# A gated attention and routing block on one core: the row maxima's transfers issued earlier, and the top two of all tokens worked out in two groups

## The chip, the cores and the metric

The kernel runs on one core of a Trainium2 chip. Its engines work side by side and meet at semaphores: TensorE (PE in the profile) does the matrix products and transposes, VectorE (DVE) and ScalarE (ACT) read its results from PSUM, GpSimd (POOL) helps, and SyncE (SP) issues nearly all transfers. The metric is the device time of one execution in microseconds.

## The reference

The block adds a gated cross attention and a gated mixture of experts to x, 32 sequences of 256 tokens with 256 values:

```
x = x + tanh(g_xattn) * attention(layernorm(x), ctx, ctx)      # 16 heads of 16, softmax over 256 keys
h = layernorm(x)                                               # 8192 tokens
probs = softmax(h @ router_w.T)                                # 8 experts
topw, topi = top_k(probs, 2);  topw = topw / (topw.sum() + 1e-6)
# each expert takes at most 1280 tokens, those of largest weight
x = x + tanh(g_ffn) * sum over the two experts of topw * (silu(h@wg) * (h@wu)) @ wd
```

## The kernel before

There are two stages, `attention` and `experts`, with a barrier of all engines between them. This case lies in the first.

`attention` is a pipeline over the 32 batches, written out by hand. Each engine runs the same `step(i)` for i from -1 to 36 in its own program order; `run` writes out steps -1 to 8 and 30 to 36 and loops over the 21 between, three to a turn. In step i each engine works on several batches: projections and their split into f16 parts for batch i, scores for i-1 (`LAG_B`), scores with the row maxima taken off, exponentials and the product with V for i-2 (`LAG_C`), the softmax sums for i-3, the output projection, the residual x1 and its statistics for i-4 (`LAG_D`), and for i-5 (`LAG_E`) the second layernorm (zr, L838), its transposes, the router product (L623) and the routing. A step goes over eight pairs of heads, t = 0 to 7: for each, TensorE makes scores into ps_s (L536) and into ps_k (L551), VectorE takes maxima of the first (L825) and ScalarE exponentials of the second (L695).

The maxima go a long way. TensorE transposes them (L574), ScalarE copies them to mrow (L667), and SyncE moves them as extra rows into qa (`max_to_rows`, L296, two transfers for each half of the heads), so that the product at L551 of the next step subtracts them. TensorE's first product of a step, key_scores(0), waits for the first half's transfers (m_stack[0]).

The softmax sums also go by memory: u to rsum (L353), rsum to den (L373), VectorE's reciprocal rec (L874), rec to rinv (L391), and rinv, spread over 128 partitions, to rb (L404), which waits for rinv to have landed (rec_out). GpSimd multiplies uc by rb into an (L464), for the output projection (L632).

The order of SyncE's list in a step is xt, cT, the second half's maxima of batch i-2, qh four times, out, rows, rsum, uc eight times, ql twice, den, kh four times, kl twice, and then what this case is about: rinv, the first half's maxima, rb, xr.

The routing of batch i-5 is done on VectorE in two pieces. `logits_top` (t = 5) takes the eight largest of the 8 logits of each token from PSUM with their indices; ScalarE takes exponentials and their sum (L722); `weights` (t = 6) works out the two weights, writes them behind the 256 values of each row of zr, so that one transfer writes rows of 264 (L346, a step later), and fills wsel, from which the second stage finds each expert's threshold. After the last step SyncE writes the last batch's rows (L421) and waits for them. The second stage begins with wsel going out to wflat (L1068).

Of the kernel before, what the change touches and what calls it, by code (L numbers as in the profile page):

```python
# [19 lines left out]
P = 128  # L20
# [12 lines left out]
K = 2  # L33
# [28 lines left out]
STACK = 16 * 3 * KC  # L62

# [34 lines left out]

def head_of(s):

    return s // 2 + HM * (s % 2)
# [7 lines left out]
def attention(nc, dram, wsel, ident, raw):  # L109
# [4 lines left out]
    with ExitStack() as es:  # L114
# [24 lines left out]
        iota_e = sb("iota_e", [P, E])  # L139
# [41 lines left out]
        zr = [sb(f"zr{n}", [P, TC, ROW]) for n in range(NBUF)]  # L181
        z2T = sb("z2T", [P, KC, S])
        top = sb("top", [P, TC, 8])
        tix = sb("tix", [P, TC, 8], U32)
        tif = sb("tif", [P, TC, K])
        ntop = sb("ntop", [P, TC])
        ex = sb("ex", [P, TC, 8])
        esum = sb("esum", [P, TC])
        dn0 = sb("dn0", [P, TC])
        dn = sb("dn", [P, TC])  # L190
        w12 = sb("w12", [P, TC, K])
        oh = sb("oh", [P, K, TC, E])
        ow = sb("ow", [P, K, TC, E])
        hit = sb("hit", [P, TC, E])
# [57 lines left out]
        top_done = sem("top_done")  # L252
        tif_done = sem("tif_done")
        ntop_done = sem("ntop_done")
        ex_done = sem("ex_done")
        dn0_done = sem("dn0_done")
        dn_done = sem("dn_done")
        w1_done = sem("w1_done")
        w2_done = sem("w2_done")
        oh_done = sem("oh_done")  # L260
        ow_done = sem("ow_done")
        hit_done = sem("hit_done")
        wt_done = sem("wt_done")
        wsel_done = sem("wsel_done")
# [17 lines left out]
        def _(sp):  # L282
# [22 lines left out]
            def step(i, r, turn):  # L305
# [34 lines left out]
                if active(i, LAG_E + 1):  # L340

                    b = i - LAG_E - 1
                    rr, _ = lagged(r, turn, LAG_E + 1)
# [30 lines left out]
                if active(i, 0):  # L374

                    sp.wait_ge(kh_done, i + 1)
                    alone(sp)
                    stack(ka[r], 0, kh, k_stack)
                    stack(ka[r], 1, kh, k_stack)
                    sp.wait_ge(kl_done, i + 1)  # L380
                    alone(sp)
                    stack(ka[r], 2, kl, k_stack)
                if active(i, LAG_C + 1):
# [8 lines left out]
                if active(i, LAG_B):  # L392

                    rr, _ = lagged(r, turn, LAG_B)
                    sp.wait_ge(x_out, uses(i, X_USES, X_MAX0) + 1)
                    alone(sp)
                    max_to_rows(rr, 0)
# [21 lines left out]
            sp.wait_ge(wt_done, B)  # L419
            alone(sp)  # L420
            sp.dma_start(token_rows(rows, B - 1, ROW), zr[(B - 1) % NBUF][:]).then_inc(rows_out, 16)  # L421
            sp.wait_ge(raw_in0, 48)
            sp.wait_ge(x1_out, 16 * B)
# [3 lines left out]
        def _(pool):  # L427
# [7 lines left out]
            nc.gpsimd.iota(iota_e[:], [[1, E]], base=0, channel_multiplier=0,  # L435
# [218 lines left out]
        def _(act):  # L654
# [4 lines left out]
            def step(i, r, turn):  # L659
# [29 lines left out]
                for t in range(PAIRS_B):  # L689
# [26 lines left out]
                    if t == 6 and active(i, LAG_E):  # L716

                        act.wait_ge(ntop_done, bE + 1)
                        if due(bE):
                            act.wait_ge(w2_done, bE)  # L720
# [3 lines left out]
                        last.then_inc(ex_done, 1)  # L724

            run(act, step)

        @block.vector
        def _(dve):
# [6 lines left out]
            dve.wait_ge(const_pool, POOL_CONSTS)  # L736

# [12 lines left out]
            def step(i, r, turn):  # L750
# [15 lines left out]
                def logits_top(b):  # L766

                    logits = ps_x[:, 0:TC * E].rearrange("p (c e) -> p c e", c=TC)
                    dve.wait_ge(x_mm, uses(i, X_USES, X_ROUTE) + 1)
                    if due(b):  # L770
                        dve.wait_ge(ex_done, b)
                    alone(dve)
                    for c in range(TC):
                        last = nc.vector.max(top[:, c, :], logits[:, c, :])
                    last.then_inc(top_done, 1)
                    dve.wait_ge(top_done, b + 1)
                    alone(dve)
                    for c in range(TC):
                        last = nc.vector.max_index(tix[:, c, :], top[:, c, :], logits[:, c, :])
                    last.then_inc(x_out, 1)  # L780
                    nc.vector.tensor_scalar(ntop[:], top[:, :, 0], -1.0, None, ALU.mult).then_inc(ntop_done, 1)
                    dve.wait_ge(x_out, uses(i, X_USES, X_ROUTE) + 1)
                    nc.vector.tensor_copy(tif[:], tix[:, :, 0:K]).then_inc(tif_done, 1)
                    dve.wait_ge(tif_done, b + 1)
                    for k in range(K):
                        last = nc.vector.tensor_tensor(oh[:, k, :, :], wide(iota_e[:], TC),
                                                       tif[:, :, k:k + 1].to_broadcast([P, TC, E]), ALU.is_equal)
                    last.then_inc(oh_done, 1)

                def weights(b):  # L790

                    dve.wait_ge(ex_done, b + 1)
                    nc.vector.scalar_tensor_tensor(out=dn0[:], in0=esum[:], scalar=1e-6, in1=ex[:, :, 1],
                                                   op0=ALU.mult, op1=ALU.add).then_inc(dn0_done, 1)
                    dve.wait_ge(dn0_done, b + 1)
                    nc.vector.tensor_scalar(dn[:], dn0[:], 1.0, None, ALU.add).then_inc(dn_done, 1)
                    dve.wait_ge(dn_done, b + 1)
                    nc.vector.reciprocal(w12[:, :, 0], dn[:]).then_inc(w1_done, 1)
                    dve.wait_ge(w1_done, b + 1)
                    nc.vector.tensor_tensor(w12[:, :, 1], ex[:, :, 1], w12[:, :, 0], ALU.mult).then_inc(w2_done, 1)  # L800
                    dve.wait_ge(oh_done, b + 1)
                    nc.vector.tensor_tensor(hit[:], oh[:, 0], oh[:, 1], ALU.add).then_inc(hit_done, 1)
                    dve.wait_ge(w2_done, b + 1)
                    for k in range(K):
                        last = nc.vector.tensor_tensor(ow[:, k, :, :], oh[:, k, :, :],
                                                       w12[:, :, k:k + 1].to_broadcast([P, TC, E]), ALU.mult)
# [10 lines left out]
                for t in range(PAIRS_B):  # L817
# [40 lines left out]
                    if t == 5 and active(i, LAG_E):  # L858
                        logits_top(bE)
# [15 lines left out]
                    if t == 6 and active(i, LAG_E):  # L875
                        weights(bE)
# [724 lines left out]
```

## Time and profile before

| | |
|---|---|
| median of 3 runs | 1604.19 us (1598.98 to 1605.3) |
| the profiled execution's own time | 1598.62 us |
| its span, first to last instruction | 1596.8 us |
| TensorE, VectorE, ScalarE, GpSimd busy | 1345.4, 1060.5, 657.4, 452.7 us |
| granted TensorE clock, mean | 0.924 |
| first stage | 0 to 829.9 us |
| loop over steps 9 to 29 | 228 to 722 us |
| expert products | from 913 us |

The profile comes from one execution. Its views used here are: busy time of the engines in stretches of time; groups of instructions by line with the idle time ahead of them and what ended it; instructions in order of time; the list of a queue's waits; and the transfers' time from issue to landing. A transfer's row in order of time is SyncE's time of issue, not that of the data. SyncE's issues aren't counted as busy time.

### The profile page before, as it was taken

What the parts mean: (1) busy time and instruction counts of PE and PEld (TensorE: products, weight loads), DVE (VectorE), ACT (ScalarE), POOL (GpSimd) and SP (SyncE); (2) the same over time, 40 slices, a digit from 0 to 9 for tenths busy, and PEclk for the clock granted to TensorE, in tenths of its full rate; (3) what the DMA queues carried; (4) which work ended last, traced back from release to release, by engine and by line L of the source; (5) the groups of instructions that cost most, each with busy time, mean ns of one, the idle gap of its engine ahead of it and who ended that gap; (6) DMA issues with size and microseconds to landing.
All of it is one profiled execution on the core that took longest, in us unless ns stands there. A gap on an engine that the chain in (4) does not pass through costs nothing. (4 is left out here: it accounts for less than half of the span.)

```text
span 1596.8 us, 34442 instructions
## 1 busy us (share of the span) xinstructions
PE 1345.4 (84%) x12245; PEld 997.3 (62%) x12245; DVE 1060.5 (66%) x2233; ACT 657.4 (41%) x1092; POOL 452.7 (28%) x451
## 2 busy tenths in 40 slices
PE   3888988988988988896731399999999999999995
PEld 2445544555545545553420188989898889898885
DVE  2767877888888878786438675747575566665432
ACT  1555555555555555554420033334343343333321
POOL 4122322322332232232110122333333333233322
PEclk9999999999999999998755599999999999999998
DMA  3233443443443333333332022332323232322121
GB/s 105 71 112 91 125 124 91 122 126 98 118 124 112 108 120 116 102 118 94 111 107 79 18 74 58 78 71 58 91 54 87 63 83 60 86 32 38 31 31 20
DMA packets 158160, 136.02 MB, mean 85 GB/s; under 512 B 28000, under 2 KB 147168, under 8 KB 158048
## 3 DMA queue, kind: packets, MB, share of 16 engines
q1 hardware_dynamic: 142688, 113.19, 24.0%
q0 software_dynamic: 15360, 21.31, 8.2%
q8 instruction: 74, 1.21, 0.3%
q14 instruction: 38, 0.31, 0.1%
HBM read 71.64 MB, written 28.97 MB: 63 GB/s over the span
## 5 line engine op out<-in xcount | busy, mean ns | idle before, releaser
L825 DVE TENSOR_REDUCE mx<-ps_s 128x4 f32<-128x1024 f32 x256 | 312.6, 1221 | 114.4 <-PE ps_s L536 111.0
L695 ACT ACTIVATE pT<-ps_k 128x1024 f32<-128x1024 f32 x256 | 261.7, 1022 | 239.3 <-PE ps_k L551 239.1
L1523 DVE SCALAR_TENSOR_TENSOR hs<-ps_u,sg 128x512 f32<-128x512 f32 x160 | 109.7, 689 | 260.5 <-ACT sg L1335 260.5
L1335 ACT ACTIVATE sg<-ps_g 128x512 f32<-128x512 f32 x160 | 95.5, 597 | 402.1 <-PE ps_u L1246 402.1
L1152 POOL DMA_INDIRECT out_rows<-y,sidx x80 | 135.4, 1693 | 419.5 <-DVE y L1509 187.3
L551 PE MATMUL ps_k<-qa,ka 49*128 49x256 f16 x1024 | 106.8, 289 | 100.9 <-DMA qa<-mrow 88.4
L1246 PE MATMUL ps_g<-zh,wh 128*128 128x256 f16 x640 | 174.9, 273 | 5.0 <-issue 2.0
L1260 PE MATMUL ps_y<-wh,hh 128*128 128x256 f16 x640 | 174.5, 273 | 2.8 <-DVE hl L1500 2.8
L1246 PE MATMUL ps_g<-zh,wl 128*128 128x256 f16 x640 | 175.0, 273 | 0.0
L1246 PE MATMUL ps_g<-zl,wh 128*128 128x256 f16 x640 | 174.9, 273 | 0.0
L1246 PE MATMUL ps_u<-zh,wh 128*128 128x256 f16 x640 | 174.6, 273 | 0.0
L1246 PE MATMUL ps_u<-zl,wh 128*128 128x256 f16 x640 | 174.5, 273 | 0.0
L1246 PE MATMUL ps_u<-zh,wl 128*128 128x256 f16 x640 | 174.5, 273 | 0.0
L1260 PE MATMUL ps_y<-wl,hh 128*128 128x256 f16 x640 | 174.4, 273 | 0.0
L1260 PE MATMUL ps_y<-wh,hl 128*128 128x256 f16 x640 | 174.4, 273 | 0.0
L565 PE MATMUL ps_v<-pT,va 128*32 128x256 f32 x2048 | 155.5, 426 | 1.1 <-ACT pT L695 1.1
L551 PEld LDWEIGHTS ps_k<-qa,ka 49*128 49x128 f16 x1024 | 29.8, 96 | 193.1 <-issue 79.6
L1136 POOL DMA_INDIRECT got<-rows,gidx x80 | 89.2, 1115 | 114.0 <-DVE sidx L1471 74.9
L493 POOL TENSOR_TENSOR ve<-mv,eps_sb 128x2 f32<-128x2 f32 x32 | 6.2, 194 | 387.5 <-DVE mv L885 387.5
L536 PE MATMUL ps_s<-ka,qa 48*128 48x256 f16 x1024 | 105.7, 286 | 7.8 <-DVE mx L825 7.6
L1500 DVE TENSOR_TENSOR hl<-hs,hh 128x512 f16<-128x512 f32 x160 | 109.5, 684 | 2.2
L1324 ACT CAST hh<-hs 128x512 f16<-128x512 f32 x160 | 98.1, 613 | 20.9 <-DVE hs L1523 20.8
(162 smaller groups left out, 2509.6 us busy)
## 6 DMA issues: line engine op xcount, KB each, us to landing
rows<-zr SPq DMA_DIRECT2D x32, 264.0 KB, 2.2
xt<-in_x SPq DMA_DIRECT2D x32, 256.0 KB, 3.9
cT<-in_ctx SPq DMA_DIRECT2D x32, 256.0 KB, 4.1
qa<-qh SPq DMA_DIRECT2D x128, 64.0 KB, 2.6
ka<-kh SPq DMA_DIRECT2D x128, 64.0 KB, 2.6
uc<-u SPq DMA_DIRECT2D x256, 32.0 KB, 2.0
rb<-rinv SPq DMA_DIRECT2D x32, 256.0 KB
xr<-in_x SPq DMA_DIRECT2D x32, 256.0 KB, 3.6
```

Source lines behind the costliest of these rows:

```text
L536: last = nc.tensor.matmul(ps_s[:, a * 512 + c * S:a * 512 + (c + 1) * S], qa[rB][lo:lo + KROWS, t, c * P:(c + 1) * P], ka[rB][lo:lo + KROW ...
L551: last = nc.tensor.matmul(ps_k[:, a * 512 + c * S:a * 512 + (c + 1) * S], ka[rC][lo:lo + KROWS + 1, t, c * P:(c + 1) * P], qa[rC][lo:lo + ...
L565: last = nc.tensor.matmul(ps_v[g // 2][32 * j:32 * j + 32, (g % 2) * S:(g % 2 + 1) * S], va[:, rr, c, head_of(s), :], pT[:, (s // 2) % NPT ...
L695: nc.scalar.activation(pT[:, t % NPT, :, :, :].rearrange("p a c q -> p (a c q)"), ps_k[:], ACT.Exp, scale=SM_SCALE / M_SCALE).then_inc(p_d ...
L825: nc.vector.tensor_reduce(mx[:, t // 4, :, :, t % 4].rearrange("p c a -> p a c"), ps_s[:].rearrange("p (a c k) -> p a c k", a=KC, c=TC), A ...
L1152: nc.gpsimd.indirect_dma_start(out=out_rows, out_offset=bass.IndirectOffsetOnAxis(ap=sidx[ep][:, t:t + 1], axis=0), in_=y[par][:, c, :], i ...
L1246: last = nc.tensor.matmul(bank[:, h * CS:(h + 1) * CS], w[:, a:a + P], zz[:, c, :], start=(k == 0), stop=(k == len(terms) - 1))
L1260: last = nc.tensor.matmul(ps_y[par][:, c * D:(c + 1) * D], hx[:, f, c * P:(c + 1) * P], w[:, a:a + D], start=(k == 0), stop=(k == len(term ...
L1324: nc.scalar.copy(hh[par][:, 2 * m:2 * m + 2, :], hs[m % 2][:]).then_inc(hh_done, 1)
L1335: nc.scalar.activation(sg[m % 2][:], ps_g[m % 2][:].rearrange("p (c q) -> p c q", c=2), ACT.Silu, scale=1.0 / (Z_SCALE * W_SCALE)).then_in ...
L1500: nc.vector.tensor_tensor(hl[par][:, 2 * m:2 * m + 2, :], hs[m % 2][:], hh[par][:, 2 * m:2 * m + 2, :], ALU.subtract).then_inc(hl_done, 1)
L1523: nc.vector.scalar_tensor_tensor(out=hs[m % 2][:], in0=ps_u[m % 2][:].rearrange("p (c q) -> p c q", c=2), scalar=H_SCALE / (Z_SCALE * W_SC ...
```

## The change

On SyncE `max_to_rows(rr, 0)` moves ahead of rinv, and the rows transfer (now 256 of the 264 values) moves from the step after the routing to the step of its zr. The routing leaves the steps: ScalarE copies the logits of each batch to `lg`, which holds all 64 tiles of 128 tokens, and `route(g)` works out the top two, the weights, `wts` and wsel for a group of tiles at once, with comparisons and reductions in place of the top-8 instructions: group 0 is tiles 0 to 57, at the end of step 34, group 1 tiles 58 to 63, after the last step. The weights are written to memory in transfers of their own, 8 values to each token's row: group 0's at the end of the first stage, group 1's in the second.

```
+ROUTE_STEP = B + 2
+GROUPS = ((0, TC * (ROUTE_STEP - LAG_E)), (TC * (ROUTE_STEP - LAG_E), T))
+def weight_cols(rows, group):
+    return rows[group[0]:group[1], :, D:ROW].rearrange("t p n -> p t n")
...
 # SyncE
-                if active(i, LAG_E + 1):
-                    sp.wait_ge(wt_done, b + 1)
-                    sp.dma_start(token_rows(rows, b, ROW), zr[rr][:]).then_inc(rows_out, 16)
+                if active(i, LAG_E):
+                    sp.wait_ge(z2_done, b + 1)
+                    sp.dma_start(token_rows(rows, b, D), zr[rr][:]).then_inc(rows_out, 16)
...
                     stack(ka[r], 2, kl, k_stack)
+                if active(i, LAG_B):
+                    sp.wait_ge(x_out, uses(i, X_USES, X_MAX0) + 1)
+                    max_to_rows(rr, 0)
...
                     sp.dma_start(rinv.rearrange("(p n) -> p n", p=P), rec[:]).then_inc(rec_out, 16)
-                if active(i, LAG_B):
-                    sp.wait_ge(x_out, uses(i, X_USES, X_MAX0) + 1)
-                    max_to_rows(rr, 0)
...
             run(sp, step)
-            sp.wait_ge(wt_done, B)
-            sp.dma_start(token_rows(rows, B - 1, ROW), zr[(B - 1) % NBUF][:]).then_inc(rows_out, 16)
+            sp.wait_ge(wt_done, 1)
+            sp.dma_start(weight_cols(rows, GROUPS[0]), wts[:, GROUPS[0][0]:GROUPS[0][1], :]).then_inc(wts_out, 16)
...
 # ScalarE
-                    if t == 6 and active(i, LAG_E):
-                        for c in range(TC):
-                            last = nc.scalar.activation(ex[:, c, :], top[:, c, :], ACT.Exp,
-                                                        bias=ntop[:, c:c + 1], accum_out=esum[:, c:c + 1])
+                    if t == 5 and active(i, LAG_E):
+                        act.wait_ge(x_mm, uses(i, X_USES, X_ROUTE) + 1)
+                        nc.scalar.copy(lg[:, bass.ts(bE, TC), :],
+                                       ps_x[:, 0:TC * E].rearrange("p (c e) -> p c e", c=TC)).then_inc(x_out, 1)
+                if isinstance(i, int) and i == ROUTE_STEP:
+                    route_exps(0)
...
 # VectorE: logits_top and weights go; at the end of step 34 and after the last step:
+            def route(g):
+                nc.vector.tensor_reduce(best[:, 0, lo:hi], lg[:, lo:hi, :], AX_X, ALU.max).then_inc(route_step, 1)
...
+                nc.vector.tensor_tensor(wts[:, lo:hi, :], ow[:, 0, lo:hi, :], ow[:, 1, lo:hi, :], ALU.add).then_inc(wt_done, 1)
...
 # second stage, SyncE, behind the transfer of wall
+            sp.dma_start(weight_cols(dram["rows"], GROUPS[1]), wts[:, GROUPS[1][0]:GROUPS[1][1], :]).then_inc(wts_in, 16)
 # second stage, GpSimd, ahead of the first gather
+            pool.wait_ge(wts_in, 16)
```

SyncE's list at the end of a written-out step, from the last key rows to the next step's first transfer, before:

```order
L303 DMA ka<-kl 16x8x256 [waits kl_done]
L303 DMA ka<-kl 16x8x256
L391 DMA rinv<-rec 128x32 [waits rec_done,rb_in]
L296 DMA qa<-mrow 1x4x256 [waits x_out]
L296 DMA qa<-mrow 1x4x256
L404 DMA rb<-rinv 128x1x512 [waits rec_out]
L411 DMA xr<-in_x 128x2x256 [waits xb_done]
L311 DMA xt<-in_x 128x2x256 [waits z_done]
```

The same place after the change (a line that is new has its own number there):

```order
L308 DMA ka<-kl 16x8x256 [waits kl_done]
L308 DMA ka<-kl 16x8x256
L301 DMA qa<-mrow 1x4x256 [waits x_out]
L301 DMA qa<-mrow 1x4x256
L402 DMA rinv<-rec 128x32 [waits rec_done,rb_in]
L409 DMA rb<-rinv 128x1x512 [waits rec_out]
L416 DMA xr<-in_x 128x2x256 [waits xb_done]
L316 DMA xt<-in_x 128x2x256 [waits z_done]
```

The two maxima transfers stood between rinv and rb, the transfer that waits for rinv's landing; now nothing stands between these two.

VectorE's list from the end of step 34 into step 35 after the change; off is the distance to the largest logit, tied and pick find the first of equal ones:

```order
L906 BN_AGGR mv<-st 128x2
L764 TENSOR_REDUCE best<-lg 128x58 [waits x_out]
L766 TENSOR_TENSOR off<-lg,best 128x464 [waits route_step]
L768 SCALAR_TENSOR_TENSOR tied<-off,descend 128x464 [waits off_done]
...
L807 TENSOR_TENSOR wts<-ow 128x464 [waits route_step]
L810 SCALAR_TENSOR_TENSOR wsel<-hit,wts 128x58x8 [waits wt_done]
L863 TENSOR_SCALAR zr<-x,mv,rs 128x256 [waits rows_out,rs2_done]
L863 TENSOR_SCALAR zr<-x,mv,rs 128x256
L889 SCALAR_TENSOR_TENSOR x<-ps_p,g_tanh,xb 128x512 [waits x1_out,xb_done,p_mm]
```

Before, zr of batch 30 followed mv directly. Now the 21 operations of group 0 stand between the two; the statistics of batch 31 come behind them.

SyncE's list at the end of the first stage and the start of the second, after:

```order
L344 DMA out_rows<-x 128x2x256 [waits x1_done]
L351 DMA rows<-zr 128x2x256 [waits z2_done]
L425 DMA rows<-wts 128x58x8 [waits wt_done]
L123 UNCONDITIONAL_BRANCH [waits x1_out,rows_out,wts_out,raw_in0]
L1088 UNCONDITIONAL_BRANCH [waits barrier_Pool_Activation_PE_DVE_SP_release]
L1093 DMA wflat<-wsel 128x8x64
```

Before, the last transfer here was the rows of batch 31 with their weights, 128x2x264.

## Rows read from the trace of the kernel before

**Rows 1.** Busy time by engine in the loop of steps 9 to 29 (clock, DMA share, GB/s last)

```profile
227.96:722.31 494.35, 428.26 (x3780) 253.03 (x3780) 398.79 (x926) 268.73 (x463) 138.85 (x168) 0.94 0.39 114
```

**Rows 2.** Groups by line, 228 to 722: count | busy, mean ns | idle before, releasers

```profile
L825 DVE TENSOR_REDUCE mx<-ps_s 128x4 f32<-128x1024 f32 x169 | 206.3, 1221 | 60.2 <-PE ps_s L536 57.5
...
L551 PE MATMUL ps_k<-qa,ka 49*128 49x256 f16 x672 | 69.8, 289 | 60.8 <-DMA qa<-mrow 59.2 <-ACT pT L695 1.6
...
L805 DVE TENSOR_TENSOR ow<-oh,w 128x16 f32<-128x16 f32 x42 | 5.5, 172 | 0.0
```

**Rows 3.** SyncE's issues in order of time, one step: start, length

```profile
464.56 1.39 SPq L296 DMA_DIRECT2D qa<-mrow  x2
...
469.00 1.25 SPq L296 DMA_DIRECT2D qa<-mrow  x2
...
487.01 0.45 SPq L391 DMA_DIRECT2D rinv<-rec  x1
487.65 1.39 SPq L296 DMA_DIRECT2D qa<-mrow  x2
489.23 0.65 SPq L404 DMA_DIRECT2D rb<-rinv  x1
```

**Rows 4.** All waits of SyncE, 88 to 228, then 228 to 722: total, times, longest

```profile
SPq L279 <- ACT mrow L667: 2.3, 5, 0.5
SPq L279 <- ACT mrow L667: 0.8, 2, 0.6
```

**Rows 5.** TensorE and ScalarE in the same step, in order of time [idle before]

```profile
467.03 0.48 PE L551 MATMUL ps_k<-qa,ka 49*128 49x256 f16 x4 [3.47 <-DMA qa<-mrow]
...
468.55 0.36 ACT L667 ACTIVATE mrow<-ps_x 8x256 f16<-8x256 f32 x1
...
485.75 1.99 PE L647 MATMUL ps_p<-zT,wq_sb 128*128 128x256 f32 x8 [0.20 <-ACT zT L685]
```

**Rows 6.** rinv: landing times 300 to 700, then SyncE in step 33

```profile
DMA to landing us min/median/max: 1.7/1.8/1.9
788.66 0.34 SPq L391 DMA_DIRECT2D rinv<-rec  x1
790.14 0.67 SPq L404 DMA_DIRECT2D rb<-rinv  x1
```

**Rows 7.** Step 32 into step 33, all engines, in order of time

```profile
763.20 0.36 ACT L667 ACTIVATE mrow<-ps_x 8x256 f16<-8x256 f32 x1
...
769.05 1.02 ACT L695 ACTIVATE pT<-ps_k 128x1024 f32<-128x1024 f32 x1
...
770.49 1.36 SPq L296 DMA_DIRECT2D qa<-mrow  x2
...
772.93 0.61 PE L551 MATMUL ps_k<-qa,ka 49*128 49x256 f16 x4 [3.53 <-DMA qa<-mrow]
```

**Rows 8.** The end of the first stage, in order of time

```profile
805.74 0.25 DVE L885 BATCH_NORM_AGGREGATE mv<-st 128x2 f32<-128x6 f32 x2
...
807.08 0.74 DVE L838 TENSOR_SCALAR zr<-x,mv,rs 128x256 f32<-128x256 f32 x2 [1.09 <-POOL rs L495]
...
817.30 0.74 DVE L880 BATCH_NORM_STATS2 st<-x 128x6 f32<-128x256 f32 x2
...
819.53 0.74 DVE L838 TENSOR_SCALAR zr<-x,mv,rs 128x256 f32<-128x256 f32 x2 [1.09 <-POOL rs L495]
...
824.22 0.25 DVE L774 MAX8 top<-ps_x 128x8 f32<-128x8 f32 x2 [3.96 <-PE ps_x L623]
...
829.87 0.38 SPq L1068 DMA_DIRECT2D wflat<-wsel  x1
```

**Rows 9.** A 512-value operation; the queue's packets, 829 to 833 and whole run

```profile
L1500 DVE TENSOR_TENSOR hl<-hs,hh 128x512 f16<-128x512 f32 x160 | 109.5, 684 | 2.2
q1 hardware_dynamic: 1184, 0.26, 30.6%
q1 hardware_dynamic: 142688, 113.19, 24.0%
```

More of the change, by code:

```diff
@@ L180, in attention @@
         rs2 = sb("rs2", [P, TC])
-        zr = [sb(f"zr{n}", [P, TC, ROW]) for n in range(NBUF)]
+        zr = [sb(f"zr{n}", [P, TC, D]) for n in range(NBUF)]
         z2T = sb("z2T", [P, KC, S])
[L183 to L194, printed above, removed]
+        lg = sb("lg", [P, T, E])
+        best = sb("best", [P, K, T])
+        off = sb("off", [P, K, T, E])
+        tied = sb("tied", [P, K, T, E])
+        pick = sb("pick", [P, K, T])
+        oh = sb("oh", [P, K, T, E])
+        offs2 = sb("offs2", [P, T, E])
+        ex_all = sb("ex_all", [P, T, E])
+        ex2 = sb("ex2", [P, T])
+        esum = sb("esum", [P, T])
+        dn0 = sb("dn0", [P, T])
+        dn = sb("dn", [P, T])
+        w12 = sb("w12", [P, K, T])
+        ow = sb("ow", [P, K, T, E])
+        hit = sb("hit", [P, T, E])
         ps_x = pb("ps_x")
@@ L382, in step @@
                     stack(ka[r], 2, kl, k_stack)
+                if active(i, LAG_B):
+                    rr, _ = lagged(r, turn, LAG_B)
+                    sp.wait_ge(x_out, uses(i, X_USES, X_MAX0) + 1)
+                    alone(sp)
+                    max_to_rows(rr, 0)
                 if active(i, LAG_C + 1):
@@ L764, in normed @@
                     last.then_inc(z_done, 1)
[L766 to L806, printed above, removed]
-                    last.then_inc(ow_done, 1)
-                    dve.wait_ge(ow_done, b + 1)
-                    nc.vector.tensor_tensor(zr[rE][:, :, D:ROW], ow[:, 0], ow[:, 1], ALU.add).then_inc(wt_done, 1)
-                    dve.wait_ge(wt_done, b + 1)
-                    dve.wait_ge(hit_done, b + 1)
-                    nc.vector.scalar_tensor_tensor(out=wsel[:, :, bass.ts(b, TC)].rearrange("p e t -> p t e"),
-                                                   in0=hit[:], scalar=-1.0, in1=zr[rE][:, :, D:ROW],
-                                                   op0=ALU.add, op1=ALU.add).then_inc(wsel_done, 1)
@@ L886, in step @@
                         last.then_inc(mv2_done, 1)
+                if isinstance(i, int) and i == ROUTE_STEP:
+                    route(0)
             run(dve, step)
+            route(1)
 Z_SCALE = 16.0
@@ L913, in load_weights, with experts @@
                  dram[("wg", "wu", "wd")[n]][bass.ds(e, 1)].rearrange("a (c p) f -> p (a c) f", p=P)).then_inc(done, 16)
-def experts(nc, dram, wsel, ident, raw):
+def experts(nc, dram, wsel, wts, ident, raw):
     out_rows, rows = dram["out_rows"], dram["rows_flat"]
@@ L1565, in block_program @@
         raw = es.enter_context(nc.sbuf_tensor("raw", [P, WCOLS], F32))
-        attention(nc, dram, wsel, ident, raw)
-        experts(nc, dram, wsel, ident, raw)
+        wts = es.enter_context(nc.sbuf_tensor("wts", [P, T, E], F32))
+        attention(nc, dram, wsel, wts, ident, raw)
+        experts(nc, dram, wsel, wts, ident, raw)
 _INS = ["x", "ctx_1024", "g_xattn", "g_ffn", "L0_xattn_Wq", "L0_xattn_bq", "L0_xattn_Wk", "L0_xattn_bk",
```

104 lines of the change are left out of this document (76 added, 28 removed).

## The prediction

> **What bounds the kernel now.** I read the stages first. The part before the experts ends at 829.9 us; its loop, [rows 1], holds 21 of the 37 steps in 494 us, 23.5 us a step. TensorE is busy 87% and VectorE 81% of it, so neither is full, and the groups by line say what each lacks: in the loop VectorE's idle time is wait for the scores, 57.5 us, and TensorE's is wait for the row maxima's transfer, 59.2 us in 21 steps, 2.8 us a step [rows 2]. So next came the queue that issues it, SyncE's, in order of time [rows 3]. From the first maxima transfer of one step (464.56) to that of the next (487.65) are 23.09 us. In between stand 16 groups of DMA issues (first 464.56, last 487.01); their lengths add up to 19.96 us, and what is left, 3.1 us, are gaps of 0.04 to 0.3 us, and one longer where a step begins. The list of the queue's own waits has 0.8 us for the whole loop [rows 4]. **So SyncE is full: the step is as long as its issue list.** TensorE starts a step 2.47 us after the maxima are issued (467.03, having stood idle 3.47 us) and was done with the step before at 487.74, 2.4 us before it could start the next [rows 5]. What is queued on SyncE between two of its waits costs nothing elsewhere; what makes SyncE wait lengthens every step.
>
> **The reordered transfers.** Before, the order is: rinv out, two maxima transfers, rb in. rb reads what rinv wrote, so it waits for rinv's landing (rec_out). rinv is issued at 487.01 and rb at 489.23, 2.22 us later [rows 3]; rinv lands after 1.7 to 1.9 us [rows 6], so the wait is met before SyncE comes to it. The two maxima transfers are what covers it. After, they stand ahead of rinv, and rb right behind it: SyncE is free again 0.64 us after rinv's issue (487.01 to 487.65 [rows 3]) and has nothing to do until rinv has landed. How long is that? Below: in the last steps, where no maxima come between, rb goes out 1.48 us after rinv (788.66 to 790.14 [rows 6]), with an empty queue. Above: 1.9 us, the latest landing in the loop, where two transfers of key rows (ka<-kl) went out just ahead of it. In the new order those rows have 1.6 us more to drain, so I take 1.6, nearer the lower row. The stall is 1.6 - 0.64 = 0.95 us a step, 0.84 to 1.26. Behind it wait xr, xt, cT, the other half's maxima, and then the whole list: since SyncE is full, all of it is added to the period. The maxima land 0.64 us earlier against rinv, but TensorE's idle time only moves: it starts each step as early as SyncE lets it, and SyncE's round is longer. That gain comes once, not per step.
>
> The Trainium skill (DMA: Bandwidth & Descriptors, "Anatomy of one DMA") puts a transfer's fixed cost at about 2.0 us, mostly the receipt of the write. The trace is a little below it (1.7 to 1.9, and 1.48 to the next issue). By that figure the stall would be 1.36 us a step and this term 36 us.
>
> Steps 3 to 31 have both, so 29 stalls: 29 x 0.95 = 27.6. Part falls into waits that are there: SyncE waits 2.3 us before the loop and 0.8 in it for ScalarE's copy of the second half's maxima [rows 4], and these go away, since that copy comes 1.6 us sooner against SyncE. **24.5 us, from 21.3 (0.84) to 33.4 (1.26).**
>
> **VectorE's and ScalarE's routing work in the loop** (about 20 short operations of some 0.17 us a step [rows 2], and two Exp on ScalarE) goes. I cost it at 0: VectorE waits 57.5 us for scores in the loop, none of SyncE's waits is on it there, and what it frees becomes more of the same idle time. Cover gone (were SyncE not full), the step could shrink to TensorE's own 20.7 us (467.03 to 487.74 [rows 5]). The new copy of the logits stands on ScalarE behind the copy of u, which waits for a transfer of uc, itself about 1.6 us later now against the step's start; TensorE's next transposes wait for it, at most some 1.5 us, less than the 2.4 us it stands idle at the end: 0. The rows transfer now waits for z2_done of its own step: that work stands at the head of VectorE's step, and SyncE comes there only behind the maxima, four issues of qh and out: 0.
>
> **Step 32.** Here rinv waits for a late reciprocal and the maxima, copied by 763.56, stand behind it until 770.49; TensorE starts step 33 at 772.93 [rows 7]. In the new order they go ahead, and TensorE can start once the last Exp of step 32 is done, 770.07. That is 2.8 us; but the other half's maxima still stand behind rinv and rb and limit what reaches the end. I take -2, from 0 to -2.8.
>
> **Group 0 in the tail.** After step 34's last VectorE work (mv, 805.74 + 0.25 [rows 8]) now stand 21 operations, 17 over 464 values and 4 over 58. A 512-value one takes 684 ns [rows 9], a 16-value one 172 [rows 2], so 464 take 0.63 and, with 0.04 between dependent ones, 0.67: 17 x 0.67 + 4 x 0.25 = 12.4, say 12.8 with the slower reciprocal. Queued behind them: zr of batch 30, for which TensorE's transposes, the router product and the last output projection wait in turn. The start moves up by 1.3 us (the weights of batch 29 no longer stand ahead of it), so zr, 807.08 before, comes at 804.7 + 12.8 - 2 = 815.5, 8.4 late. The weights of batch 30, again 1.3 us ahead of the statistics at 817.30, are gone: 7.1 late from there. The first look at the last logits, 824.22, becomes 831.3; then a copy on ScalarE (0.4 with its handovers) and 21 operations over 48 and 6 values, 17 x 0.245 + 4 x 0.21 = 5.0: VectorE ends at 836.7. The stage ended at 829.87 with the last rows' landing [rows 8].
>
> **The weights' own transfer.** 58 tiles x 128 rows = 7424 runs of 32 bytes, 464 per DMA engine, issued once zr of batch 31 is done (819.53 + 0.74 + 7.1 = 827.4) and its rows are issued, 828.1, and the stage waits for it. No row has such a store. Bounds: below, the time is covered by VectorE (836.7). The nearest row is the store of wsel with runs of 256 bytes: 30.6% of 16 engines in 4 us over 1184 packets is 16.5 ns each [rows 9], so 1.4 + 464 x 0.0165 = 9.1 us, landing at 837.2. Above, the mean packet of the queue over the run, 24.0% x 16 x 1596.8 / 142688 = 43 ns: 21.4 us, 849.5. I take 837.4: **the tail is 7.5 us longer, from 6.8 to 19.7** (group 1's transfer, 768 runs, is waited for by GpSimd much later: 0).
>
> By the figure of about 10.5 ns a packet in the Trainium skill (DMA: Bandwidth & Descriptors, "Bandwidth") it would take 1.4 + 4.9 us and be covered.
>
> **Sum.** 24.5 + 7.5 = 32.0. The profiled execution took 1598.6 us (span 1596.8), so 1630.6. The median of the three runs, 1604.2, is 5.6 above it; I put the forecast between, at **1633**. A difference of under 0.5%, 8 us, can't be told from no change here.
>
> **The rivals.**
> *SyncE's list is not what sets the step* and the stall falls into slack: then only the tail is left, 1598.6 + 7.5 = 1606, median some 1609, within the bound of no change. For it: gaps could hold short waits that the list doesn't name. Against: the list names nearly none, and TensorE would start the step at once if the maxima came sooner. 12%. The Trainium skill (DMA: Bandwidth & Descriptors, "Issuing engines are not separate DMA queues") calls the time to initiate a DMA usually small against the transfer, which would make this case the likely one; here the 0.64 us issues add up to 86% of the step.
> *Faster:* the step is bound by the round from maxima to TensorE, ScalarE and back to SyncE's second maxima (464.56 to 469.00), and the 0.64 us of earlier issue come off it in 30 steps: -19, with the tail +7.5, some 1589 to 1592. It decides if rinv lands within 0.64 us of issue or the stall lies in a wait already there. For it: TensorE does wait for exactly this transfer. Against: 0.8 us of such waits in 21 steps. 9%.
> *The small runs cost far more than 43 ns* (they go into rows just written): at 80 ns the tail is +37, 1660 and more. Nothing bears it out but the missing row. 8%.
> *The forecast,* 71%: own range 1621 to 1655.
>
> So the range is 1606 to 1655: it takes in the own range and the upper half of the first rival, and leaves out the faster one and the far end. Slower by over 0.5% (above 1612): 0.78; within: 0.13; faster (below 1596): 0.09.
>
> **What would show it.** SyncE's queue in the loop: maxima, rinv, then a wait for rinv of about 1 us a step, 25 us and more in all, and a period of 24.3 us where 23.4 was. The gap from rinv to rb 1.5 to 1.9 us. TensorE's idle time at the step's start longer, not shorter; VectorE's busy time lower by some 90 us and the step none the shorter. TensorE's step 33 starting right behind the last Exp. 12.8 us of wide operations ahead of zr of batch 30, and the stage's end waiting for the weights' transfer by 1 us or less. Wrong would be: a period of 23.4 or less, an empty gap on SyncE of other cause, a transfer of 20 us or more at the end.

## The result and the profile after

The changed kernel takes 1632.3 us (median of 4 runs, 1629.6 to 1634.7) where the kernel before, on the same chip, takes 1603.5. The ratio is 1.018 (95% interval 1.016 to 1.021): **slower by 1.8%, 29 us**, against a forecast of 1633 with a range of 1606 to 1655. The profiled execution took 1629.6 us with a span of 1627.9, against 1598.6 and 1596.8 before.

The loop of steps 9 to 29 first, from one rinv issue to the one 21 steps on: the window, its length, busy time of TensorE, its weight loads, VectorE, ScalarE and GpSimd with counts, then clock, DMA share, GB/s.

```profile
234.05:746.82 512.77, 434.08 (x3780) 255.17 (x3780) 350.20 (x525) 257.87 (x399) 138.82 (x169) 0.93 0.38 109
```

This answers to [rows 1]. The step is 512.77 / 21 = 24.42 us; between the same issues before, 227.40 and 721.75, it was 23.54. VectorE lost 49 us of work in 21 steps, and the step grew by 0.88 us. (In the whole run VectorE's busy time fell from 1060.5 to 1003.5 us.)

Groups by line in the same stretch (count, busy and mean ns, idle time before with its releasers), the counterpart of [rows 2]:

```profile
L850 DVE TENSOR_REDUCE mx<-ps_s 128x4 f32<-128x1024 f32 x168 | 204.8, 1219 | 128.3 <-PE ps_s L541 125.8
L556 PE MATMUL ps_k<-qa,ka 49*128 49x256 f16 x672 | 69.9, 289 | 61.0 <-DMA qa<-mrow 55.6 <-ACT pT L700 5.4
```

VectorE's freed time has turned into waiting for scores, 125.8 us where 57.5 stood. TensorE waits for the maxima as long as ever, 55.6 us (59.2). Its list of waits in the same stretch has the rest (total, times, longest):

```profile
PE ps_x L513 <- ACT lg L724: 15.4, 18, 1.8
```

The transposes of z now wait behind the new copy of the logits, a wait that the kernel before doesn't have.

SyncE, which sets the step, in order of time (start, length), against [rows 3]:

```profile
478.38 1.39 SPq L301 DMA_DIRECT2D qa<-mrow  x2
479.96 0.34 SPq L402 DMA_DIRECT2D rinv<-rec  x1
481.47 0.67 SPq L409 DMA_DIRECT2D rb<-rinv  x1
...
484.35 1.26 SPq L301 DMA_DIRECT2D qa<-mrow  x2
...
502.38 1.39 SPq L301 DMA_DIRECT2D qa<-mrow  x2
```

and what its waits are, for the loop, then for the whole run (total, times, longest), against [rows 4], with rinv's landing times between 300 and 700 us, against [rows 6]:

```profile
SPq L284 <- DMA rinv<-rec: 20.9, 21, 1.2
SPq L284 <- DMA rinv<-rec: 32.8, 32, 1.2
DMA to landing us min/median/max: 1.4/1.4/1.4
```

A wait that did not exist is now there once a step, 1.0 us each. rb goes out 1.51 us behind rinv (479.96 to 481.47). The reader should also see that rinv now lands in 1.4 us, not 1.8: with the maxima and not the key rows just ahead of it, it lands as fast as in the emptied queue of the last steps.

TensorE's and ScalarE's rows of the same step, against [rows 5]: TensorE starts 2.46 us after the maxima's issue, as before, and has stood idle 2.99 us.

```profile
480.84 0.39 PE L556 MATMUL ps_k<-qa,ka 49*128 49x256 f16 x4 [2.99 <-DMA qa<-mrow]
482.27 0.36 ACT L672 ACTIVATE mrow<-ps_x 8x256 f16<-8x256 f32 x1
```

Steps 32 and 33, against [rows 7], in order of time (raw is an expert's weights, 1 MB):

```profile
771.39 0.61 PE L556 MATMUL ps_k<-qa,ka 49*128 49x256 f16 x4 [5.48 <-DMA qa<-mrow]
...
789.56 0.39 PE L556 MATMUL ps_k<-qa,ka 49*128 49x256 f16 x4 [0.82 <-ACT pT L700]
...
792.09 0.46 SPq L936 DMA_DIRECT2D raw<-in_L_ffn_wg  x1
792.66 1.24 SPq L301 DMA_DIRECT2D qa<-mrow  x2
...
799.69 0.61 PE L556 MATMUL ps_k<-qa,ka 49*128 49x256 f16 x4 [4.21 <-DMA qa<-mrow]
```

Step 32 starts 22.4 us late (749.02 before), step 33 only 16.6 (772.93), directly behind step 32's last exponential; then the fifth key scores of step 33 wait 4.2 us for the other half's maxima, and most of the gain is gone. Before, the fifth key scores of that step came 7.8 us after the same transfers' issue (774.95 to 782.71) and did not have to wait for them.

The end of the stage, against [rows 8], VectorE's and SyncE's rows in order of time:

```profile
825.91 0.25 DVE L906 BATCH_NORM_AGGREGATE mv<-st 128x2 f32<-128x6 f32 x2
826.08 0.60 DVE L764 TENSOR_REDUCE best<-lg 128x58 f32<-128x464 f32 x1
...
830.76 1.54 DVE L780 TENSOR_TENSOR off<-offs,best 128x464 f32<-128x464 f32 x1
832.33 1.58 DVE L783 SCALAR_TENSOR_TENSOR tied<-off,descend 128x464 f32<-128x464 f32 x1
...
839.64 0.72 DVE L863 TENSOR_SCALAR zr<-x,mv,rs 128x256 f32<-128x256 f32 x2
...
848.59 0.75 DVE L901 BATCH_NORM_STATS2 st<-x 128x6 f32<-128x256 f32 x2
...
852.07 0.46 SPq L425 DMA_DIRECT2D rows<-wts  x1
855.58 0.20 DVE L764 TENSOR_REDUCE best<-lg 128x6 f32<-128x48 f32 x1 [4.03 <-ACT lg L724]
...
859.28 0.24 DVE L810 SCALAR_TENSOR_TENSOR wsel<-hit,wts 128x48 f32<-128x48 f32 x1
860.01 0.38 SPq L1093 DMA_DIRECT2D wflat<-wsel  x1
```

zr of batch 30 is 32.6 us late, the statistics of batch 31 31.3, the stage's end 30.1, the span 31.1. VectorE's last operation ends at 859.52 and the stage ends 0.5 us later, so the store of the small runs, issued at 852.07, is just covered. (In the program rows ahead of the prediction the branch named L1088 stands on line 1089.)

### The profile page after: what moved, and what is told of

Its sections match the earlier page's. It is cut to its first block and busy times, and to the rows that moved or that the text cites. A ratio compares the mean times of both kernels' runs of the same rounds, so it can differ in the third digit from the quotient of the medians.

```text
span 1627.9 us, 33648 instructions
## 1 busy us (share of the span) xinstructions
PE 1353.3 (83%) x12245; PEld 1000.7 (61%) x12245; DVE 1003.5 (62%) x1667; ACT 642.9 (39%) x1000; POOL 453.7 (28%) x451
```

## The experiments

Three theories were to be told apart. **T1**, the prediction's: SyncE's list of issues is the step, and a wait put into it is added to the period. **T2**: the list isn't the step; what was lost came with the routing's new place. **T3**: the round from the maxima's issue through TensorE and ScalarE back to SyncE's next maxima is the step, so earlier maxima must help. The step below is the time between the rinv issues of steps 9 and 30, over 21. "Round" is the mean time from the first-half maxima's issue to the second half's, over those steps (12 to 20 of each trace) where TensorE's first product is shown waiting for them; "rest" is the step less the round. Ratios are to the kernel before in runs on the same chip.

| kernel | us | ratio (95%) | step | round | rest | stage end |
|---|---|---|---|---|---|---|
| before | 1600.7 to 1603.5 | | 23.54 | 4.69 | 18.85 | 829.9 |
| changed | 1632.3 | 1.018 (1.016, 1.021) | 24.42 | 6.22 | 18.20 | 860.0 |
| e1 order back | 1611.2 | 1.005 (1.003, 1.007) | 23.52 | 4.71 | 18.81 | 843.2 |
| e2 order alone | 1622.0 | 1.012 (1.009, 1.015) | 24.33 | 6.19 | 18.14 | 852.2 |
| e3 rb late | 1600.9 | 1.000 (0.998, 1.001) | 23.41 | 5.26 | 18.15 | 827.7 |
| e4 loads on ScalarE | 1624.6 | 1.015 (1.012, 1.017) | 24.29 | 5.37 | 18.92 | 851.5 |
| e5 route early | 1620.9 | 1.013 (1.010, 1.016) | 24.32 | | | 848.6 |
| e6 stores on ScalarE | 1567.0 | 0.979 (0.976, 0.981) | 22.28 | 5.29 | 16.99 | 798.1 |
| e7 loads on ScalarE, later | 1587.7 | 0.992 (0.990, 0.993) | 22.90 | 4.48 | 18.42 | 817.6 |
| e8 all | 1546.9 | 0.967 (0.965, 0.969) | 21.59 | 4.67 | 16.92 | 773.8 |
| e9 raw late | 1623.1 | 1.015 (1.013, 1.017) | 24.32 | | | 853.6 |
| e10 xr early | 1540.4 | 0.962 (0.960, 0.963) | 21.40 | 4.37 | 17.03 | 771.9 |

**e1: the changed kernel with the old order of transfers.**

```
                     stack(ka[r], 2, kl, k_stack)
-                if active(i, LAG_B): ... max_to_rows(rr, 0)
                 ... sp.dma_start(rinv..., rec[:])
+                if active(i, LAG_B): ... max_to_rows(rr, 0)
```

> The changed kernel with SyncE's order of before: rinv, the first half's maxima, rb. Theory (SyncE's list sets the step, and the stall behind rinv is the loss in the loop): the loop goes back to 23.4 us a step, SyncE's waits for rinv fall from 32.8 us to about 3, and the time by 22 to 25, to 1608, ratio to before 1.001 to 1.005; the tail stays 7 to 10 us longer than before. Rival (the loss in the loop comes from the routing's new place, the logits copy on ScalarE behind the copy of u): the loop keeps 24.3 us a step and the time stays above 1625.

Measured: 1611.2. The step is that of before, 23.52 against 23.54, though VectorE does no routing in it, and SyncE shows no wait for rinv in the loop. So moving the routing out of the steps is worth nothing there, and what it costs lies outside the loop: the stage ends 13.3 us late in the profiled execution, 2.3 of it already there when the loop ends (724.07 against 721.75), and the kernel takes 8 us more by the ratio.

**e2: the kernel before with the new order alone.**

```
+                if active(i, LAG_B): ... max_to_rows(rr, 0)
                 ... sp.dma_start(rinv..., rec[:])
-                if active(i, LAG_B): ... max_to_rows(rr, 0)
```

> The kernel before with only the first half's maxima moved ahead of rinv; the routing stays in the steps. Theory: the loop goes to 24.3 us a step and the time up by 20 to 25 us, to 1624 to 1628; VectorE's routing work in the step makes no difference. Rival (routing's new place is what costs): no more than 1606. Second rival (TensorE's wait for the maxima sets the step): 19 us faster than before.

Measured: 1622.0, 2 us under the expected range. The swap alone lengthens the step by 0.79 us, and the wait is the one seen in the changed kernel. Wait of SyncE in e2, 228 to 700 us:

```profile
SPq L279 <- DMA rinv<-rec: 18.7, 19, 1.0
```

T2 falls: by the ratios the swap costs 19 us and the routing (e1) 8, which is 27 of the 29.

**e3: the changed kernel, rb issued in the next step behind cT.** The maxima stay early, rinv's landing is covered by xr, xt and cT.

```
                     sp.dma_start(cT[...], token_rows(ctx_t, i + 1, S))
+                if active(i, LAG_D):
+                    sp.wait_ge(rec_out, 16 * (b + 1))
+                    sp.dma_start(rb[...], rinv...)
```

> The changed kernel with rb moved behind the next step's xt and cT: the maxima stay ahead of rinv, and three other transfers, with their gaps 2.3 us, stand between rinv and rb, so that SyncE need not wait. Theory: 23.4 us a step as in e1, waits for rinv under 4 us in all, 1606 to 1609: the maxima's 0.64 us earlier issue is worth nothing a step. Rival (the round from maxima to TensorE and back sets the step): 0.6 us a step less than before, 1590 or less.

Measured: 1600.9, 5 us under the expected 1606 to 1609. SyncE's rows in order of time (xr, xt and cT stand where the dots are):

```profile
484.06 1.39 SPq L301 DMA_DIRECT2D qa<-mrow  x2
485.64 0.34 SPq L410 DMA_DIRECT2D rinv<-rec  x1
...
488.78 0.67 SPq L329 DMA_DIRECT2D rb<-rinv  x1
489.65 1.24 SPq L301 DMA_DIRECT2D qa<-mrow  x2
```

The same work without the stall gives back 30 us. Early maxima give 0.11 us a step against e1, not the 0.64 by which they are early: T3 falls for this kernel. (e3 differs from e1 in rb's place too, so the gain below belongs to both together.) In all e3 is 10 us faster than e1, and most of that comes where the list isn't full: 2.5 us before the loop (rinv of step 9 at 227.66, in e1 230.12), 2.4 in it, 4.3 between steps 30 and 32 (761.82 against 771.01), the rest in the drain.

**e4: the kernel before with xt, cT and xr issued by ScalarE at the step's start.** If SyncE's list is the step, three issues less must shorten it.

```
-  SyncE: xt, cT ahead of the second half's maxima; xr behind rb
+  ScalarE, behind the query projection's bias: xt, cT, xr
```

> The kernel before with the issues of xt, cT and xr moved from SyncE's list to ScalarE's, at the head of its step behind the copy of q, where it stands idle 3 us: nothing computed differs. Theory (SyncE's list is the step): 1.15 us of issues and some 0.8 of gaps less a step, so 21.4 to 21.7 us a step and 50 to 58 us less in all, 1546 to 1554. Rival (the step is set by the data's round trip or by TensorE and VectorE): within 5 us of before.

Measured: 1624.6, a miss, with the sign wrong. The list of waits says where it went: 51.2 us in 19 steps for ScalarE's copy of the second half's maxima, a wait that hardly existed ([rows 4]). All engines in order of time:

```profile
479.15 1.38 SPq L296 DMA_DIRECT2D qa<-mrow  x2
479.25 0.39 ACTq L676 DMA_DIRECT2D xt<-in_x  x1
479.87 0.38 ACTq L682 DMA_DIRECT2D cT<-in_ctx  x1
480.51 0.38 ACTq L688 DMA_DIRECT2D xr<-in_x  x1
...
482.91 0.61 PE L533 MATMUL ps_k<-qa,ka 49*128 49x256 f16 x4 [3.94 <-DMA qa<-mrow]
...
484.57 0.36 ACT L649 ACTIVATE mrow<-ps_x 8x256 f16<-8x256 f32 x1
485.02 1.22 SPq L296 DMA_DIRECT2D qa<-mrow  x2
```

The three 256 KB loads leave right behind the maxima, and TensorE starts 3.76 us after the maxima's issue (mean of 18 steps 3.30; before, 2.50 in 17). And there is a second limit just under the list: the round itself. In the ten kernels of the table with a round, the shortest is 4.25 us in a single step (of e6): 2.45 to TensorE's start, 1.35 to the copy, 0.36 the copy, the rest to the issue. In the kernel before the list between the two maxima (rb, xr, xt, cT) is 4.69, 0.44 above that. T1 as I had put it is too wide: the list is the step, but what stands between the two maxima counts only above the round.

**e6: e3 with the two stores of a step (out, rows) issued by ScalarE at t = 2.** They stand in the rest of the list, outside the round.

```
-  SyncE, behind qh: out_rows<-x1, rows<-zr
+  ScalarE, behind the key projection's bias (t == 2): out_rows<-x1, rows<-zr
```

> The changed kernel with the reciprocals' broadcast issued a step later (the version that ran at 1600.9 us with 23.40 us a step) and now also the two stores of a step, the attention's output and the rows, issued by ScalarE behind the key projection's bias instead of by SyncE. They stand between the second-half maxima and the first-half maxima in SyncE's list, where they take 1.28 us of issue time (470.32 to 471.60). Theory that SyncE's list of issues is the step in every part of it: 1.28 us less a step, 22.1 us a step, some 38 us less over 30 steps, about 1562 us. Rival, that another round caps the step there as it did when three loads were moved away from between the two maxima: 23.2 us or more a step, about 1597 us, and SyncE shows a new wait of some 1.2 us a step, named by what caps it.

Measured: 1567.0, and the step 22.28. The rest shrank from 18.15 to 16.99, 1.16 of the 1.28 us of issue time that left; the round stayed. That shows T1 where e4 could not.

**e7: e3 with xt and cT issued by ScalarE at t = 2 and xr at t = 7.**

```
-  SyncE: xr behind rinv; xt, cT ahead of rb
+  ScalarE: xt, cT at t == 2, xr at t == 7
```

> The same version at 1600.9 us, with the three 256 KB loads of a step (two of input rows, one of context) issued by ScalarE, two of them behind the key projection's bias and the third at the step's end, instead of by SyncE between the two transfers of the maxima. The earlier move of the same loads put them at the step's start, beside the landing of the first-half maxima, and lost 0.9 us a step. Theory that the issues between the two maxima are only worth what lies above the round of issue, landing, TensorE's scores, ScalarE's copy: that part of the list is 5.59 us here (484.06 to 489.65), the shortest round seen is 4.26 us, so at most 1.3 us a step are gained although 2.5 us of issues leave: 22.1 us a step, about 1561 us. Rival, the list alone: 2.5 us a step less, 20.9, about 1526 us. Second rival, the moved loads slow the maxima's landing wherever they are issued: no gain, 1600 or above.

Measured: 1587.7, a miss: 27 us above the forecast of 1561 and 12 under the second rival's 1600. The round went from 5.26 to 4.48, near its floor, as expected, though from less (the forecast had taken 5.59 from one step); but the rest grew from 18.15 to 18.42, which I can't explain. SyncE waits again inside the round, for rinv and then for the copy (21 times each, 18.0 and 11.3 us): that part is now the round's, not the list's.

**e5: the changed kernel, group 0 right behind zr in step 34**, where VectorE stands idle from 812.0 to 822.3.

```
                         last.then_inc(z2_done, 1)
+                    if t == 0 and isinstance(i, int) and i == ROUTE_STEP:
+                        route(0)
...
-                if isinstance(i, int) and i == ROUTE_STEP:
-                    route(0)
```

> The changed kernel with one difference: the first group's eighteen operations are written on VectorE right behind the normalised rows of step 34 instead of behind that step's last instruction. In the changed kernel VectorE is idle from 812.0 to 822.3 us before the group, and the group then holds the rows of token block 30 until 839.6. Theory (my prediction's: the tail's 7.5 us are the group on VectorE's chain, not its work): most of its 13.6 us fall into that idle time and about 3 us stick out, so the kernel gains 8 to 10 us on the changed one, about 1623 us, and the first look at the thresholds starts at about 846 instead of 855.6. The loop keeps its 24.4 us a step. Rival: the tail waits for something else (the weights' transfer, a round over the DMA queue), then under 3 us are gained.

Measured: 1620.9; by the ratios 9.0 us less than the changed kernel. (The group has 21 operations, not the eighteen of the expectation.) The first look at the last logits is at 844.11, 11.5 earlier; 0.9 of that was there before the group began (zr of step 34 at 810.37 against 811.26). So nearly the whole tail of the routing was its place in VectorE's order, not its work.

**e9: the changed kernel, the 1 MB transfer behind the second half's maxima in steps 33 and 34.**

```
                     max_to_rows(rr, 1)
+                if isinstance(i, int) and B < i < B + PREP:
+                    load_weights(sp, dram, raw, 0, i - B - 1, raw_in0)
```

> The changed kernel with one difference: in steps 33 and 34 the expert weights' 1 MB transfer is issued right behind the second-half maxima, not right ahead of them. In the changed kernel TensorE's fifth key scores of step 33 wait 4.21 us for those maxima, issued 0.57 us behind the 1 MB transfer (792.09, 792.66) and landing some 7 us after their issue. Theory: the maxima's small transfer sits behind the large one's packets; with the order turned round that wait shrinks to under 1 us and the kernel gains 3 to 4.5 us on the changed one's 1632, about 1628. Rival: the maxima land late for another reason (the step is short, and the reciprocals' round precedes them), then the wait stays and nothing is gained, within 1 us.

Measured: 1623.1, 5.4 us less by the ratios, whose intervals overlap, so that the gain is not clear of noise; what shows the cause is the wait. The fifth key scores' row in e9 has a wait for ScalarE alone; the one for the maxima is gone:

```profile
791.19 1.22 SPq L301 DMA_DIRECT2D qa<-mrow  x2
...
795.74 0.40 PE L558 MATMUL ps_k<-qa,ka 49*128 49x256 f16 x4 [1.21 <-ACT pT L702]
```

A small transfer issued 0.57 us behind a 1 MB one let TensorE on after 7.0 us (792.66 to 799.69); ahead of it, within 4.6.

**e8: e3, e5, e6, e7 and e9 together, and e10: e8 with xr at t = 4.**

```
-                    if t == 7 and active(i, LAG_D - 1):
+                    if t == 4 and active(i, LAG_D - 1):
                         ... act.dma_start(xr[:], token_rows(x, b, D))
```

> All of it together: the changed kernel with the broadcast a step later, stores and loads issued by ScalarE, the first routing group written early in step 34, and the expert weights' 1 MB transfer issued behind the second-half maxima instead of ahead. If list and round act one behind the other, the gains add: 1.28 us and 1.3 us a step, to 20.8 us a step, which is just about TensorE's own busy time (61.8 us in three steps, 20.6 each), so TensorE becomes the bound and I expect 21.2 us a step, some 66 us less in the loop, and 12 us less in the tail: about 1523 us. Rival: something else takes over at 22 us a step (ScalarE now issues 5 transfers in its program, some 3 us a step), about 1550 us.

> The version that ran at 1547 us (stores and loads issued by ScalarE, broadcast a step later, early routing group, 1 MB transfer behind the maxima) with one difference: the third load of a step is issued by ScalarE behind the copy of the first-half maxima, in the step's middle, not at its end. There it went out at 477.30 beside the first-half maxima at 477.29, whose landing then let TensorE start 3.00 us after the issue; without a load beside it that was 2.47 to 2.56 us, and with three loads beside it 3.76 us. Theory that a large load issued beside the maxima delays their landing by 0.2 to 0.5 us each: the start comes back to 2.5 us, the step from 21.13 to about 20.7 us, the kernel to about 1535 us. Rival, that the 3.00 us are chance or the queue's own: 21.1 us a step, 1545 to 1549 us.

Measured: 1546.9 and 1540.4. e8 missed its number, 1523, by 24 us, and came within 4 us of its rival's 1550: the rest fell to 16.92 like e6's, but the round was 4.67, with xr leaving beside the maxima. e8's rows, then e10's:

```profile
477.29 1.38 SPq L301 DMA_DIRECT2D qa<-mrow  x2
477.30 0.38 ACTq L716 DMA_DIRECT2D xr<-in_x  x1
...
480.29 0.39 PE L528 MATMUL ps_k<-qa,ka 49*128 49x256 f16 x4 [0.84 <-DMA qa<-mrow]
```

```profile
479.29 1.38 SPq L301 DMA_DIRECT2D qa<-mrow  x2
...
481.77 0.39 PE L528 MATMUL ps_k<-qa,ka 49*128 49x256 f16 x4 [1.58 <-DMA qa<-mrow]
```

From the maxima's issue to TensorE's start the mean is 2.78 us in e8 (20 steps, up to 3.10) and 2.49 in e10 (19 steps, up to 2.57): one load beside them costs 0.29, e4's three 0.80. The round falls to 4.37, the step only to 21.40, not the 20.7 that I had expected; that number started from 21.13 for e8, where the mean of its loop is 21.59. By the ratios e10 is 8.5 us faster than e8, where 12 were expected. **e10 beats both kernels**, by 3.8% the one before and by 5.6% the changed one (1540.4 / 1632.3).

## Why the prediction came out as it did

The sum was 32.0 us in the profiled execution. It measured 31.1 in the span, 30.1 of it at the stage's end. The mechanism of the loss, SyncE's wait for rinv in a list that is full, was right; that 1633 and 1632.3 lie within 1 us of each other is luck, since terms below were off by up to 4 us in both directions. The steps:

- **SyncE is full.** Right for this change (e1, e2, e3, e6), but told too simply: it missed that the round stands 0.44 us under the part of the list between the two maxima (e4). For the forecast this didn't matter, since the stall was added to that part.
- **The stall, 0.95 us a step, 24.5 in all.** The swap cost 0.88 us a step and 22.4 up to step 32's start. The term that was mis-sized is rinv's landing: I took 1.6 us to rb's issue, between 1.48 and 1.9, and it was 1.50, next to the lower bound of 1.48, from which 0.86 follows. In e2, with the swap alone, step 32 starts 22.1 us late. The 2.0 us that the prediction cites from the Trainium skill (DMA: Bandwidth & Descriptors, "Anatomy of one DMA") is that section's fit for transfers issued by GpSimd; this one, issued by SyncE, landed after 1.4.
- **TensorE's idle time longer at the step's start.** Wrong in its place: 55.6 us in 21 steps where 59.2 stood. What the stall adds appears in the step's end. SyncE comes to uc later, and ScalarE waits longer for it ahead of the copy of u; TensorE then waits for what stands behind that copy. ScalarE's wait for uc in the 21 steps before, after and in e2, then TensorE's wait for the exponentials in e2 (total, times, longest):

```profile
ACT u L706 <- DMA uc<-u: 37.2, 20, 3.1
ACT u L711 <- DMA uc<-u: 75.1, 21, 4.7
ACT u L706 <- DMA uc<-u: 72.8, 21, 4.6
PE ps_k L551 <- ACT pT L695: 19.5, 18, 2.0
```

  In the changed kernel the transposes of z wait 15.4 us for the logits' copy and the key scores 5.4 for exponentials (1.6 before). The logits' copy is only the first thing behind the copy of u and not the cause: e2 doesn't have it, and there the exponentials are waited for, 19.5 us, with 56.1 at the step's start. The prediction had this wait (at most 1.5 us; the longest is 1.8) and rightly costed it at 0, but did not see that it takes idle time away from the step's start. In all TensorE idles 12.6 us more in the 21 steps (66.1 to 78.7) and is busy 5.8 longer (428.3 to 434.1).
- **The routing's work in the loop at 0, the logits' copy at 0, the rows transfer at 0.** Shown by e1, whose step is that of before within 0.02 us. The copy takes 178 ns. VectorE's busy time fell by 57.0 us in the whole run, not by the 90 that the prediction gave as a sign: the work that left was 2.3 us a step, not 20 times 0.17, and the period that it named, 23.4 to 24.3, was 23.54 to 24.42.
- **Step 32, -2.** Its end gained 5.7 us (22.4 late to 16.6), twice the 2.8 that I had as the most. I had taken its last exponential as fixed at 21.05 us from its start, and it ended after 18.02. What was missed is TensorE's clock: before, its first 12.8 us of this step run at a granted clock of 0.54; after, only the first 3.6 us are at 0.50. The step's length goes with that stretch, and the order of the transfers doesn't set it, as e2 and e9 show (last section); so these 3 us are luck too. Step 33 gave 4.4 back, by a stall that the prediction did not name: the second half's maxima behind the 1 MB transfer (e9). At VectorE's mv, 20.2 late, 2.2 us of the gain were left. Two errors of 3 to 4 us hid each other.
- **Group 0, 12.8 us.** It took 13.6. The wide operations are 0.60 to 0.64 us as worked out from [rows 9] (the last, wsel, 0.95), but two took 1.54 and 1.58 us, 1.8 us more together, both beside GpSimd's an and xb. Less the 22.4 of the loop, the statistics were 8.9 late, not 7.1.
- **Group 1, 5.0 us.** 3.9: from the tenth on, its operations follow each other at 0.08 to 0.25 us, not at the 0.21 to 0.245 reckoned.
- **The weights' transfer, 9.1 us.** It landed after 7.5, so 13.1 ns a run (7.5 - 1.4, over 464), under the 16.5 of the nearest row, and VectorE covers it to within half a microsecond. By the figure that the prediction cites from the Trainium skill (DMA: Bandwidth & Descriptors, "Bandwidth"), some 10.5 ns a packet, it would have landed after 6.3 us; the measured time is longer, but just covered as well.
- **The tail, 7.5.** 7.7 from step 32's start to the stage's end. e1 puts the routing's price at 8 us in the medians.

Of the rivals, SyncE's list not being the step is excluded by e2, the faster one by e3, and the dear small runs by their landing time. The Trainium skill (DMA: Bandwidth & Descriptors, "Issuing engines are not separate DMA queues") says two things that bear on this. One is that the time to initiate a transfer is usually small beside the transfer. For one transfer the trace agrees: e6's two stores take 1.28 us to issue together, and in e3 each lands 2.1 to 2.2 us after its issue. But the issues add up on one queue, so that the small time is worth 34 us here: that is what e6 gained by moving two a step. The other is that transfers of all issuing engines interleave on the same 16 DMA engines; the trace agrees: the maxima on SyncE's queue were delayed by loads issued by ScalarE (2.50 to 3.30 us).

## What to carry to other kernels

Where a queue's issues follow one another without a wait, its list is the period, and the order in it decides: a transfer that reads what the one before wrote needs something between the two that is as long as the landing. Taking issues off such a queue pays by the time that they took, but only down to the next round of dependent work, and the moved transfers must not leave beside a small one that an engine waits for. Work gathered at the end costs by what is queued behind it on its engine, so put it where that engine is idle.

## What the runs showed of the hardware

**VectorE and GpSimd hold each other up.** GpSimd's rows of the stretch in which two of VectorE's operations took 1.54 and 1.58 us:

```profile
830.54 1.26 POOL L469 TENSOR_TENSOR an<-uc,rb 128x512 f32<-128x512 f32 x1 [3.33 <-issue]
831.76 1.66 POOL L493 TENSOR_TENSOR xb<-xr,bo_g 128x512 f32<-128x512 f32 x1
```

The first began at 830.76, beside an, and ended at 832.30, 0.50 us after an had (831.80); xb then took 1.66 us where an took 1.26, and the second, begun at 832.33, ended 0.49 after xb. In e5 the same pair met another VectorE operation (1.58 us, two tensor inputs), while a reduction between, with one input, kept its 0.64 us at 816.01 beside xb. The Trainium skill (SBUF — State Buffer, "SBUF: two separate sides") says that a VectorE operation with two SBUF inputs and a GpSimd operation that reads SBUF take one pair of ports in turn, each for a whole instruction. The trace agrees.

**TensorE's clock.** The granted clock in the loop is 0.94 before, 0.93 after, 0.98 in e8 and 0.99 in e10, where TensorE idles 66.1, 78.7, 40.8 and 42.1 us of the 21 steps; for the same products it is busy 428.3 us before and 407.4 in e10. Step 32 shows its two levels, in the windows view with the granted clock third from the end, first of the kernel before:

```profile
749.02:761.80 12.78, 12.06 (x78) 5.58 (x78) 5.55 (x6) 5.33 (x7) 2.49 (x2) 0.54 0.33 104
761.80:771.00 9.20, 7.60 (x83) 4.42 (x82) 7.27 (x24) 5.34 (x10) 0.00 (x0) 1.00 0.03 7
```

and then of the changed one:

```profile
771.39:775.00 3.61, 3.61 (x30) 1.32 (x32) 1.87 (x3) 1.31 (x2) 0.00 (x0) 0.50 0.31 97
775.00:789.50 14.50, 12.81 (x134) 7.41 (x130) 9.16 (x10) 9.03 (x12) 2.51 (x2) 1.00 0.23 71
```

Before, TensorE had idled 6.49 us ahead of the step and then worked 12.8 us, nearly all of them at 1.2 GHz; after, it had idled 5.48 and was back at 2.4 GHz after 3.6 us. The shorter idle time alone doesn't explain that: e9, with the same order of transfers, idles only 4.36 us ahead of step 32 and then stays at 1.2 GHz for over 9 us:

```profile
768.30:777.50 9.20, 8.48 (x64) 3.17 (x66) 4.32 (x5) 3.84 (x5) 2.50 (x2) 0.50 0.42 125
```

What the low stretch costs can be read from step 32 of six kernels, from its start to its last exponential: 18.0 us (changed) and 18.1 (e5) with some 4 us at 0.50; 19.9 (e2), 20.0 (e1) and 20.2 (e9) with 9 and more; 21.05 before. The order of the transfers doesn't decide which it is: changed, e5, e2 and e9 have the same one. How much of the gains in the loop comes from a faster TensorE was not measured by itself.

**Open:** why e7's rest is 0.27 us longer than e3's, and why e10's step stayed at 21.40 when the round came down to 4.37; what sets the length of the stretch at 1.2 GHz in step 32.
